# An LSTM with residual: order of the first loads, of the first transposes, and the place of the transposes of x's next sixteen steps

**Profiler page.** One profiled execution on the slowest core, in us unless ns is written; L12 is line 12 of the kernel. 1 busy time (PEld: TensorE's weight loads), 2 busy tenths in 40 slices (PEclk: granted clock), 3 DMA queues, 4 the chain that ended last, 5 costly groups with the idle time before them and its releaser, 6 DMA issues.

```text
span 487.8 us, 72963 instructions
## 1 busy us (share of the span) xinstructions
PE 473.6 (97%) x33339; PEld 412.3 (85%) x33339; DVE 316.6 (65%) x1733; ACT 351.5 (72%) x2693; POOL 100.3 (21%) x410
## 2 busy tenths in 40 slices
PE   8689999999999999999999999999999999999995
PEld 7578888888888888888888888888888888888884
DVE  1456666666666676666767666676766667666664
ACT  1357777777777777777777777777777777777774
POOL 5011212221122211222122121222212222121120
PEclk9979999999999999999999999999999999999998
DMA  5000001000000000000000000000000000000000
GB/s 199 8 9 10 13 13 18 10 9 10 9 9 11 9 11 9 10 10 9 11 9 10 9 9 10 10 10 11 10 10 10 9 9 9 10 1 8 12 5 16
DMA packets 41183, 7.17 MB, mean 15 GB/s; under 512 B 40125, under 2 KB 40621, under 8 KB 41133
## 3 DMA queue, kind: packets, MB, share of 16 engines
q1 hardware_dynamic: 40612, 5.07, 6.7%
q10 hardware_dynamic: 520, 1.66, 1.0%
HBM read 4.60 MB, written 2.10 MB: 14 GB/s over the span
## 4 chain that ended last, share of the span: by engine, by line
PE 93%; DMA 2%; ACT 2%; issue 1%; DVE 0%; ACTq 0%; SPq 0%; DVEq 0%
PE gates_ps L453 71%; PE proj_ps L486 21%; DMA x_rows<-in_x_dram 1%; DMA wx<-in_L_cond_Wx_dram 1%; ACT tanh_c L299 0%; ACT scan L291 0%; ACTq L253 0%; ACT hist L277 0%; DVE h L383 0%; PE gates_ps L517 0%; ACT f_gate L287 0%; ACT o_gate L295 0%; ACT xproj_first L310 0%; ACT gates_ps L266 0%; PE turn_ps L446 0%
## 5 line engine op out<-in xcount | busy, mean ns | idle before, releaser
L453 PEld LDWEIGHTS gates_ps<-h,wh 128*32 128x32 f32 x32768 | 324.7, 109 | 55.9 <-DVE h L383 49.0
L453 PE MATMUL gates_ps<-h,wh 128*32 128x32 f32 (+1 forms) x32768 | 353.6, 193 | 6.7 <-issue 4.7
L287 ACT ACTIVATE f_gate<-gates_ps 128x8 f32<-128x8 f32 x512 | 90.7, 177 | 102.2 <-PE gates_ps L453 102.2
L241 POOL COPY wx_piece<-wx 128x128 f32<-128x128 f32 x256 | 78.1, 305 | 343.8 <-DVE h L383 343.0
L486 PE MATMUL proj_ps<-xT,wx_piece 128*128 128x128 f32 x512 | 125.6, 327 | 0.0
L371 DVE TENSOR_TENSOR scan<-f_gate,states 128x8 f32<-128x8 f32 x256 | 44.0, 172 | 98.7 <-ACT f_gate L287 98.6
L291 ACT ACTIVATE scan<-gates_ps 128x16 f32<-128x16 f32 x512 | 98.8, 193 | 3.8 <-PE gates_ps L453 0.2
L383 DVE TENSOR_TENSOR h<-o_gate,tanh_c 128x8 f32<-128x8 f32 x512 | 85.9, 168 | 24.1 <-ACT o_gate L295 0.2
L266 ACT COPY gates_ps<-xproj 128x48 f32<-128x48 f32 x472 | 96.9, 205 | 0.0
L486 PEld LDWEIGHTS proj_ps<-xT,wx_piece 128*128 128x128 f32 x512 | 76.5, 188 | 10.5
L375 DVE TENSOR_TENSOR_SCAN turn_ps<-scan 128x24 f32<-128x24 f32 x256 | 55.5, 217 | 22.8 <-ACT scan L291 0.8
(11 more groups left out here) (52 smaller groups left out, 60.9 us busy)
## 6 DMA issues: line engine op xcount, KB each, us to landing
rows<-in_x_dram SPq DMA_DIRECT2D x240, 8.0 KB, 1.7
out_dram<-rows SPq DMA_DIRECT2D x240, 8.0 KB
wx<-in_L_cond_Wx_dram ACTq DMA_DIRECT2D x2, 512.0 KB, 5.1
wh<-in_L_cond_Wh_dram ACTq DMA_DIRECT2D x1, 512.0 KB, 6.3
wh<-in_L_cond_Wh_dram SPq DMA_DIRECT2D x1, 512.0 KB, 4.6
rows<-in_x_dram SPq DMA_DIRECT2D x16, 2.0 KB
out_dram<-rows SPq DMA_DIRECT2D x16, 2.0 KB
rows<-in_x_dram SPq DMA_DIRECT2D x16, 6.0 KB
```

The lines of the kernel that those rows point to most:

```text
L241: copied = nc.gpsimd.tensor_copy(wx_piece[t % BODY][:, :], wx[:, c, P * m:P * (m + 1)])
L287: nc.scalar.activation(f_gate[:, c:c + 1, :], preact(t, 2 * c, 1), ACT.Sigmoid).then_inc(f_ready[c], 1)
L453: last = nc.tensor.matmul(gates_ps[U * a:U * (a + 1), bank, at:at + N * (z1 - z0)], wh[:, c, col:col + U], h[:, c, z0:z1, :].rearrange("p ...
```

**Starting point.**

- time, median of 3 runs: 490.62 us (490.27 to 491.03)
- the profiled execution: its own time: 489.64 us
- its span in the profile: 487.8 us
- PE busy: 473.6 us (97%)
- PE weight loads busy: 412.3 us (85%)
- ACT busy: 351.5 us (72%)
- DVE busy: 316.6 us (65%)
- chain that ended last: PE: 93%
- chain: matmuls of L453 and of L486: 71% and 21%
- chain: DMA of x_rows and of wx: 1% and 1%

**Computes.**

```python
def reference(x, h0, Wx, Wh, b):            # x (8, 256, 256), h0 (8, 256), Wx and Wh (256, 1024), b (1024,)
    xW = jnp.einsum('ntd,dk->ntk', x, Wx) + b
    c0 = jnp.zeros_like(h0)
    def step(carry, xw_t):
        prev_h, prev_c = carry
        a = xw_t + prev_h @ Wh
        i = sigmoid(a[:, :H]); f = sigmoid(a[:, H:2*H]); o = sigmoid(a[:, 2*H:3*H]); g = tanh(a[:, 3*H:])
        next_c = f * prev_c + i * g
        next_h = o * tanh(next_c)
        return (next_h, next_c), next_h
    _, hs = jax.lax.scan(step, (h0, c0), jnp.swapaxes(xW, 0, 1))
    return x + jnp.swapaxes(hs, 0, 1)
```

**Patch.** ScalarE's queue no longer issues x_lead, so that Wx's first half is its first load; SyncE's queue issues x_lead behind x_first. SyncE issues x_rows ahead of Wh's first half. TensorE transposes both halves of x_first, and then both of x_lead; VectorE copies xT_first in two copies, one per half, in place of one. There is one warm-up matmul in place of two behind these transposes. The transposes of x_rows move from between the pieces of c = 1 to behind the whole projection, where TensorE waits for all of xproj_first first. VectorE copies xT behind its five pieces of the projection and behind the doubling of wh.

```diff
--- before.py
+++ after.py
@@ -189,11 +189,12 @@
                 sp.dma_start(out_squares[where], tile).then_inc(rows_stored, 16)
 
             sp.dma_start(x_first[:, :], x_steps[0:BLOCK]).then_inc(x_first_loaded, 16)
+            sp.dma_start(x_lead[:, :], x_steps[BLOCK:FIRST]).then_inc(x_first_loaded, 16)
             sp.dma_start(b_in[:, :], b.rearrange("(m p) -> m p", p=P)).then_inc(b_loaded, 16)
             sp.dma_start(cond_in[:, :], cond[:, :]).then_inc(cond_loaded, 16)
             sp.wait_ge(wx_loaded[0], 16)
+            sp.dma_start(x_rows[:, :], x[:, FIRST:FIRST + BLOCK, :]).then_inc(x_rows_loaded, 16)
             sp.dma_start(wh[:, 0, :], Wh[0:P, :]).then_inc(wh_loaded, 16)
-            sp.dma_start(x_rows[:, :], x[:, FIRST:FIRST + BLOCK, :]).then_inc(x_rows_loaded, 16)
             sp.wait_ge(edges_set, 2)
             for i in range(PARTS):
                 load_rows(0, i)
@@ -250,7 +251,6 @@
 
         @block.scalar
         def _(act):
-            act.dma_start(x_lead[:, :], x_steps[BLOCK:FIRST]).then_inc(x_first_loaded, 16)
             for c in range(NC):
                 act.dma_start(wx[:, c, :], Wx[P * c:P * (c + 1), :]).then_inc(wx_loaded[c], 16)
             act.dma_start(wh[:, 1, :], Wh[P:2 * P, :]).then_inc(wh_loaded, 16)
@@ -398,8 +398,8 @@
             nc.vector.memset(hist[:, :, :, :, :], 0.0).then_inc(zeros_set, 1)
             nc.vector.memset(h[:, :, 0:BODY - 1, :], 0.0).then_inc(zeros_set, 1)
             dve.wait_ge(x_turned, 1)
-            nc.vector.tensor_copy(xT_first[:, :, :].rearrange("p c r -> p (c r)"), turn_ps[:, 0:H0_AT]
-                                  ).then_inc(xT_first_set, 1)
+            for c in range(NC):
+                nc.vector.tensor_copy(xT_first[:, c, :], turn_ps[:, FIRST * N * c:FIRST * N * (c + 1)]).then_inc(xT_first_set, 1)
             nc.vector.tensor_scalar(bias[:, 0:NC * G], turn_ps[:, B_AT:B_AT + NC * G], GAIN[I], None, ALU.mult
                                     ).then_inc(bias_set, 1)
             nc.vector.tensor_scalar(bias[:, NC * G:NM], turn_ps[:, B_AT + NC * G:B_AT + NM], GAIN[G], None, ALU.mult
@@ -407,21 +407,21 @@
             for c in range(NC):
                 nc.vector.tensor_scalar(h[:, c, BODY - 1, :], turn_ps[:, H0_AT + N * c:H0_AT + N * (c + 1)], 1.0, None,
                                         ALU.mult).then_inc(h_ready[c], 1)
-            dve.wait_ge(x_turned, 2)
-            nc.vector.tensor_copy(xT[:, :, :, :].rearrange("p q c i -> p c q i"),
-                                  turn_ps[:, H_AT:H_AT + NC * P].rearrange("p (c q i) -> p c q i", c=NC, q=NQ)
-                                  ).then_inc(xT_set, 1)
             dve.wait_ge(bias_set, 2)
             dve.wait_ge(zeros_set, 9)
             dve.wait_ge(pads_set, 3)
             for m in BY_DVE:
                 copy_proj(FIRST_ORDER.index(m) + 1, m, xproj_first, first_ps[m][:, 0:FIRST * N]).then_inc(xproj_ready, NC)
+            dve.wait_ge(wh_loaded, 16 * NC)
+            nc.vector.tensor_scalar(wh[:, :, G * HID:4 * HID], wh[:, :, G * HID:4 * HID], 2.0, None, ALU.mult
+                                    ).then_inc(wh_scaled, 1)
+            dve.wait_ge(x_turned, 2)
+            nc.vector.tensor_copy(xT[:, :, :, :].rearrange("p q c i -> p c q i"),
+                                  turn_ps[:, H_AT:H_AT + NC * P].rearrange("p (c q i) -> p c q i", c=NC, q=NQ)
+                                  ).then_inc(xT_set, 1)
             dve.wait_ge(xT_set, 1)
             nc.vector.memset(states_of(1), 0.0).then_inc(zeros_set, 1)
             dve.wait_ge(zeros_set, 10)
-            dve.wait_ge(wh_loaded, 16 * NC)
-            nc.vector.tensor_scalar(wh[:, :, G * HID:4 * HID], wh[:, :, G * HID:4 * HID], 2.0, None, ALU.mult
-                                    ).then_inc(wh_scaled, 1)
 
             for k in range(NBLK):
                 for s in range(BLOCK):
@@ -495,9 +495,9 @@
             warm_up(6)
             pe.wait_ge(x_first_loaded, 32)
             for c in range(NC):
-                at = FIRST * N * c
-                nc.tensor.transpose(turn_ps[:, at:at + P], x_first[:, P * c:P * (c + 1)], ident[:, :])
-                nc.tensor.transpose(turn_ps[:, at + P:at + FIRST * N], x_lead[:, P * c:P * (c + 1)],
+                nc.tensor.transpose(turn_ps[:, FIRST * N * c:FIRST * N * c + P], x_first[:, P * c:P * (c + 1)], ident[:, :])
+            for c in range(NC):
+                nc.tensor.transpose(turn_ps[:, FIRST * N * c + P:FIRST * N * (c + 1)], x_lead[:, P * c:P * (c + 1)],
                                     ident[0:LEAD * N, 0:LEAD * N])
             pe.wait_ge(cond_loaded, 16)
             for c in range(NC):
@@ -505,8 +505,9 @@
                                     ident[0:N, 0:N])
             pe.wait_ge(b_loaded, 16)
             nc.tensor.transpose(turn_ps[:, B_AT:B_AT + NM], b_in[:, :], ident[0:NM, 0:NM]).then_inc(x_turned, 1)
-            warm_up(2)
-            pe.wait_ge(xT_first_set, 1)
+            warm_up(1)
+
+            pe.wait_ge(xT_first_set, NC)
             pe.wait_ge(bias_set, 2)
             for c in range(NC):
                 pe.wait_ge(h_ready[c], 1)
@@ -518,10 +519,9 @@
                                             start=(c == 0), stop=(c == NC - 1), skip_group_check=True)
                     if c == NC - 1:
                         last.then_inc(piece_done, 1)
-                    if c == NC - 1 and m == NM - 1:
-                        pe.wait_ge(x_rows_loaded, 16)
-                        turn_x()
             pe.wait_ge(xproj_ready, BLOCK)
+            pe.wait_ge(x_rows_loaded, 16)
+            turn_x()
             pe.wait_ge(wh_scaled, 1)
             pe.wait_ge(seeded, 1)
             with pe.Fori(0, T, BODY) as t:
```

**Forecast.** It took TensorE, with two waits for loads, to bound the time before step 0, the loop's 256 steps keeping their work. The terms 1.19 + 0.15, about 1.3 us, off 490.6 gave 489.3 us, range 488.3 to 490.7.

**Effect.** Run time went up by 0.61%.

| | before | after |
|---|---|---|
| time, median of 9 runs each | 489.90 us (487.92 to 491.03) | 492.59 us (491.40 to 494.23) |
| ratio to before | | 1.0061, 95% interval 1.0044 to 1.0077 |
| the profiled execution: its own time | 489.64 us | 492.53 us |
| its span in the profile | 487.8 us | 490.7 us |

The account below looks back on a forecast made before the run.

Parts of the forecast that it names:

- the start of the projection: Before the loop: with Wx issued first, the projection's first matmul starts 0.2 to 0.4 us earlier.
- The 1.45 us: ScalarE's issue of x_lead ahead of Wx: much of its 1.45 us may be the queue's first issue, whatever it loads.
- The wait for x_rows: Inside the projection: without TensorE's 0.81 us wait and the transposes after it, step 0 comes 1.19 us earlier.
- The fast rate of TensorE: Projection matmuls, 0.253 us each in c = 0, 0.149 later: if the fast rate comes at a fixed moment, earlier start buys half.
- The rival with the instructions: Loop's first pass: instructions arrive on their own schedule, an earlier step 0 only waits longer; time stays near 490.6 us.
- The way to slower: Before the loop: x lands 1 us later under Wx, c = 1 runs at 0.253, 1.7 us more; 491.9 us, slower 0.07.

**Why the prediction was wrong.**

The prediction gave 489.3 us, 1.3 us faster than the 490.6 us known then; the change made the kernel 0.6% slower (ratio 1.0061, 1.0044 to 1.0077; 489.9 to 492.6 us).

**The main cause.** Wx and Wh's second half now go out before x has landed. ScalarE issues Wx's two halves and Wh's second half, 512 KB each, from 0.76 us on (before from 2.24), and x_lead (32 KB) is the second load of SyncE's queue. x_lead landed at 8.21 us, 6.70 after its issue; the transposes, and with them the projection, wait for it. Before, ScalarE issued x_lead first, and the transposes of x began at 4.04 us, with both loads of x landed by 3.57. The projection's first matmul moved from 7.07 to 10.71 us. Four runs show it. With x_lead put back ahead of Wx, and all else of the change kept, the kernel took 488.8 us, 0.9971 of before (0.9955 to 0.9986). With only the moves of loads in the kernel before, it took 492.6 us, 1.0061 of before, the whole loss. With Wx held until x was there, x_lead landed 2.57 us after it was issued, from the same place in the same queue, and the kernel took 488.7 us, 0.9990 of before (0.9974 to 1.0006). With only Wh's second half held, it landed at 6.11 us and the time was 1.0020 of before (1.0009 to 1.0031). x_lead is not the only load that this holds up: b and cond (4 and 8 KB), which stand behind it in SyncE's queue and which TensorE transposes right behind x, landed at 8.48 and 8.74 us, against 3.75 and 3.92 before. So the loss is not bound to x_lead: cond's transposes ran at 9.11 us, and its landing at 8.74 would by itself have held the start nearly as long.

**The step that failed: the start of the projection.** The prediction took it 0.2 to 0.4 us earlier; it came 3.64 us later. It did name that Wx now competes with x's loads, but gave that no term in the sum. The trace of the kernel before could have priced it: there, x's loads were over before Wx's packets came in mass (up to 4.0 us ScalarE's queue had moved 0.16 MB, x_lead's part included, SyncE's 0.14), and x_rows, 128 KB issued behind large loads, took 4.95 us:

```profile
7.37 4.95 DMA x_rows<-in_x_dram
```

As an estimate from that one row, x_lead, out at 1.5 us, would have landed at 6.5. From x's landing to the first matmul the changed kernel takes 10.71 - 8.21 = 2.5 us, so the start would have been put at 9.0, 1.9 us later: more than the 1.19 us of the gain. Even that falls short of the 3.64 us measured.

**The 1.45 us.** The prediction held that the 1.45 us of ScalarE's first issue might be the queue's own, whatever it loads. They are not: with Wx first, its two issues together took 0.87 us from 0.76 on. They go with x_lead on ScalarE's queue; on SyncE's its issue took 0.76 us as the second load and 0.83 as the first. Wx's first half landed at about 4.2 us instead of 6.94, far earlier than thought, and it was worth nothing, since x was the later of the two.

**The wait for x_rows: right.** Before, TensorE stood 0.81 us for x_rows inside the projection and then transposed it there. The prediction's term was 1.19 us less between the first matmul and step 0; measured were 8.87 us before and 7.73 after, 1.14 less, though c = 0 took 4.16 us where it had taken 4.05. With x_lead back on ScalarE's queue it was 7.72. With the moves of loads alone it was 8.04: the idle 0.81 us goes as soon as x_rows is issued earlier. The transposes under the seed, the later copy of xT and the earlier doubling of wh cost nothing that shows: from the end of ScalarE's last piece of the projection to step 0 it was 15.94 - 15.26 = 0.68 us before and 18.44 - 17.75 = 0.69 after.

**The fast rate of TensorE: not at a fixed moment.** The prediction feared that the faster pace of the matmuls comes at a fixed moment, and so halved the gain of an earlier start. The sixteen matmuls of c = 0 took (14.87 - 10.71) / 16 = 0.26 us each, those of c = 1 0.149, as before (0.253 and 0.149). With a fixed moment c = 0 would have run fast in the changed kernel. The pace follows the granted clock: from start to start a matmul takes 0.27 us at the 1.2 GHz level and 0.14 at the 2.4 GHz level, and the clock rose at 14.61 us in the changed kernel and at 10.74 before, near the end of c = 0 both times. When it rises is not set by the start of the projection alone: with Wx held, the first eight matmuls of c = 0, from 7.61 us on, ran at the 2.4 GHz level, the clock fell at 8.75 us, after TensorE had stood 1.70 us for Wx, and rose again at 12.16. With x_lead put back, where the start came 0.32 us earlier, c = 1 began 0.22 us earlier.

**The rival with the instructions: fell.** It held that the instructions of the loop's first pass arrive on a schedule of their own, so that an earlier step 0 only waits longer. The first pass stands for "issue" as before (4.6 us in all after, 4.7 before), but this follows the loop's start. From step 0 to the end of the first such stand it was 3.49 us before, 3.97 after, and 3.57 with x_lead put back, where step 0 came 1.47 us earlier and the time fell by 0.3%. Over the eight traces step 0 began anywhere from 14.5 to 18.5 us, and what lay behind it took 471.1 to 472.5 us, with no trend by the start. Part of that spread may be the clock: from 32 to 36 us the granted clock was 1.00 before and 0.61 in the changed kernel. What this costs, no run separates.

**The way to slower.** The prediction gave 0.07 to a slower kernel, by x landing 1 us later under Wx and c = 1 at the slow rate, 491.9 us. The first part was the right cause with the wrong size: x landed 4.6 us later (8.21 against 3.57). The second did not happen.

A rule of the Trainium skill bears on the wait for x_lead. Its page "DMA: Bandwidth & Descriptors", section "Queues, rings and completion order", says that each transfer engine takes the queues in turn and drains a whole packet, which can be many descriptors, from one before it goes to the next. By that rule a queue with few small loads is served only after a lump of the other. This trace agrees that the queues take turns in lumps: from 2.5 to 3.5 us ScalarE's queue moved 102 packets and SyncE's 7, from 3.5 to 4.0 it was 31 against 131, and from 4.5 to 5.5 it was 102 against none. What the profile counts as a packet is a single piece of a load (102 of them are 0.39 MB, some 4 KB each), so that its counts do not tell how long the lumps of the rule are. The same page's section "Why a DMA increments its semaphore by 16 and not by 1" has the slowest dimension of a load set how many engines it is spread over; x_lead's is 4. By that rule it would be on four engines, and the trace agrees: x_lead is complete in four parts and x_first in sixteen. Whether this makes x_lead late is not shown. Loads of 128 KB with 16 in that place were as late when they came second: 7.99 us for a larger x_lead in that shape, 8.03 for x_first, against 8.21. But they have four times the bytes, and eight of the larger x_lead's sixteen parts were there by 6.40 us.

What stays open: whether each engine alternates strictly load by load (with x_lead ahead of x_first, the packets of x came spread over 3 us and not in one burst), how late a load of 32 KB over sixteen engines would be, and why ScalarE's queue takes 1.45 us to issue x_lead.

**What to carry to other kernels.**

When a large load is moved forward, look up which small loads now go out beside it and who waits for them: an early weight is worth nothing while the activations that it multiplies are behind it. Put the small loads that are wanted first ahead of the large ones in time, not only in their own queue: here that was done by x_lead ahead of Wx in ScalarE's queue, or by holding Wx until x had landed. Keep loads that are wanted late (here Wh's second half, 2.1 us of x_lead's delay) out until the first ones have landed. Of this change, what paid was the rest of it, the earlier x_rows above all and perhaps the transposes behind the projection: 0.3% with x_lead left where it was.

**What the hardware showed that was not expected.**

- The issue of a load of 32 rows, 4 steps by 8 sequences, took 1.45 us of ScalarE's queue as its first load, and 0.83 us of SyncE's queue as its first or 0.76 as its second, against 0.36 to 0.46 us for half of Wx, which has 16 times the bytes.
- The granted clock of a view is to be held against the pace of the matmuls. The view by windows of the kernel before shows 1.00, the 2.4 GHz level, at 8 to 10 us, and that of the changed kernel 0.50, the 1.2 GHz level, at 12 to 14 us, after TensorE had stood idle for 3.8 us; each stretch has nine matmuls of the same shape (columns: window, PE busy, PEld, DVE, ACT, POOL, PEclk, DMA share, GB/s):

```profile
8.00:10.00 2.00, 2.00 (x9) 2.00 (x9) 0.00 (x0) 0.00 (x0) 0.29 (x1) 1.00 0.88 283
```

```profile
12.00:14.00 2.00, 2.00 (x9) 2.00 (x8) 0.00 (x0) 0.00 (x0) 0.00 (x0) 0.50 0.00 0
```

The two do not disagree about the chip. The trace before has no record of the clock until 10.74 us, and the view shows 1.00 where there is none; at 10.74 the first record begins, with 1.00, and there the pace goes from 0.27 to 0.14 us from one matmul's start to the next. In all eight traces the pace of the projection changes where a record does. So the 1.00 at 8 to 10 us is a gap in the record, and the pace is that of the 1.2 GHz level.

- The stands for "issue" in the loop's first pass come every 128 matmuls with their 128 weight loads (93 + 2 + 33 weight loads in the changed kernel from 22.41 to 24.35 us); in the kernel before they end 3.9 us apart. This agrees with the Trainium skill, "Advanced Engine Details and Errata", section "ISA Cache", where a line of the instruction cache holds 256 instructions. That the stands wait for such lines is not shown by any run.
